# A two-layer attention kernel: low parts of the attention on VectorE, the residual by transposes, and an earlier load of weights

### Which function is being tuned?

```python
# x: (4, 56, 56, 256); _gn: group norm over 32 groups of 8 channels
# layer 0: x = x + attention(_gn(x)) over all 3136 positions of an image, 8 heads of 32
qkv = einsum('bhwc,cd->bhwd', x, w_qkv)   # then softmax(q k^T * scale) v
return einsum('bhwc,cd->bhwd', out, w_proj)
# layer 1: x = x + conv(_gn(x)); attention along each image row, with a sigmoid
f = einsum('bhwc,ck->bhwk', x, Wf) + bf
g = einsum('bhwc,ck->bhwk', x, Wg) + bg
h = einsum('bhwc,co->bhwo', x, Wh) + bh
scores = einsum('bhik,bhjk->bhij', f, g)
out = einsum('bhij,bhjo->bhio', sigmoid(scores), h)
```

### Which lines change?

VectorE does the subtractions for the low parts of the attention, and the zeroing of the pads, both from GpSimd. In VectorE's program the subtraction for chunk s + 1 stands ahead of the residual addition of chunk s. The products of y with the identity get `is_transpose=True`. The weights of layer 1 are asked for at step 0 instead of 3, and split at step 6 and 7 instead of 5 and 6. TensorE's wait for the pads moves from the start to step 9.

```diff
-        att_split_high, att_split = sem("att_split_high", "ACT"), sem("att_split", "POOL")
+        att_split_high, att_split = sem("att_split_high", "ACT"), sem("att_split", "DVE")
...
-        y_added, pads, padded = sem("y_added", "PE"), sem("pads", "POOL"), sem("padded", "POOL")
+        y_added, padded = sem("y_added", "PE"), sem("padded", "DVE")
...
@@ sync @@
-                    if s == 3:
+                    if s == 0:
                         load_rest()
...
@@ tensor, residual(n) @@
                                 last = nc.tensor.matmul(bank_o[e][:, at_cols], pair(y[:, n % YR, ch, e], q),
-                                                        k["ident"][:], start=q == 0 and ch == 0, stop=False)
+                                                        k["ident"][:], start=q == 0 and ch == 0, stop=False,
+                                                        is_transpose=True)
...
-                pe.wait_ge(padded, START + 1)
...
                     if s == BEHIND:
                         pe.wait_ge(w_split, START + 4)
+                        pe.wait_ge(padded, START + 4)
...
@@ scalar @@
-                    if s == 5:
+                    if s == 6:
                         act.wait_ge(w_loaded, START + 16 * 7)
                         nc.scalar.copy(w_high[:, :, FG:], w_all[:, :, FG:]).then_inc(w_split, 1)
...
@@ gpsimd @@
-                def split_att(n):
-                    pool.wait_ge(att_split_high, START + n + 1)
-                    nc.gpsimd.tensor_tensor(att_low[:, n % AR], att[:, n % AR], att_high[:, n % AR].bitcast(F32),
-                                            ALU.subtract).then_inc(att_split, 1)
-
-                for t in (y[:].rearrange("p n h e r t -> p n h (e r) t"), yn_high[:], yn_low[:]):
-                    rows = t.rearrange("p n h r t -> p (n h r) t")
-                    nc.gpsimd.memset(rows[:, :, SIDE:ROW].bitcast(F32), 0.0).then_inc(pads, 1)
-                nc.gpsimd.memset(fg[:, :, :, CW:CW + ROW - SIDE], 0.0).then_inc(pads, 1)
-                split_att(0)
-                pool.wait_ge(pads, START + 4)
-                pool.sem_inc(padded, 1)
...
-                    if s + 1 < N:
-                        split_att(s + 1)
...
@@ vector @@
+                def split_att(n):
+                    dve.wait_ge(att_split_high, START + n + 1)
+                    v.tensor_tensor(att_low[:, n % AR], att[:, n % AR], att_high[:, n % AR].bitcast(F32),
+                                    ALU.subtract).then_inc(att_split, 1)
...
                 split_w(slice(0, FG), 1)
+                split_att(0)
+                for t in (y[:].rearrange("p n h e r t -> p n h (e r) t"), yn_high[:], yn_low[:]):
+                    rows = t.rearrange("p n h r t -> p (n h r) t")
+                    v.memset(rows[:, :, SIDE:ROW].bitcast(F32), 0.0).then_inc(padded, 1)
+                v.memset(fg[:, :, :, CW:CW + ROW - SIDE], 0.0).then_inc(padded, 1)
...
                         gn[b % 2].spread(dve, b // 2)
+                    if s + 1 < N:
+                        split_att(s + 1)
                     if s < N:
                         add_residual(s)
-                    if s == 6:
+                    if s == 7:
                         split_w(slice(FG, WN), 3)
```

### Where does the old version spend its time?

One profiled execution on the slowest core, in us unless ns is written; L12 is line 12 of the kernel. 1 busy time (PEld: TensorE's weight loads), 2 busy tenths in 40 slices (PEclk: granted clock), 3 DMA queues, 4 the chain that ended last, 5 costly groups with the idle time before them and its releaser, 6 DMA issues. The chain is left out here.

```text
span 3099.1 us, 77224 instructions
## 1 busy us (share of the span) xinstructions
PE 2995.5 (97%) x32636; PEld 1415.8 (46%) x32636; DVE 2777.6 (90%) x1999; ACT 2718.4 (88%) x3446; POOL 432.2 (14%) x590
## 2 busy tenths in 40 slices
PE   7998999999999999999999999999999999968999
PEld 6886333333333333333333333333333333327887
DVE  5764999999999999999999999999999999965553
ACT  5555999999999999999999999999999999953443
POOL 2222011111111111111111111111111111123210
PEclk9999999999999999999999999999999999978999
DMA  8878432243323333323432343224322333235422
GB/s 301 308 296 307 127 56 55 58 110 58 59 63 105 53 59 91 78 54 59 102 68 55 53 121 61 47 52 120 59 49 55 53 61 58 42 87 168 132 90 67
DMA packets 144449, 302.08 MB, mean 97 GB/s; under 512 B 19732, under 2 KB 116464, under 8 KB 143088
## 3 DMA queue, kind: packets, MB, share of 16 engines
q1 hardware_dynamic: 119472, 207.72, 19.6%
q0 software_dynamic: 24640, 89.53, 17.9%
HBM read 117.67 MB, written 103.81 MB: 71 GB/s over the span
## 5 line engine op out<-in xcount | busy, mean ns | idle before, releaser
L957 ACT ACTIVATE b_prob<-b_scores 128x448 f32<-128x448 f32 (+1 forms) x2800 | 2379.2, 918 | 19.7 <-PE b_scores L780 16.7
L790 PE MATMUL b_out<-b_prob,b_v_st 128*32 128x448 f32 x11200 | 1342.6, 551 | 0.8 <-ACT b_att L845 0.6
L780 PE MATMUL b_scores<-b_q_st,b_k_st 32*128 32x448 f32 x16800 | 1235.8, 395 | 14.4 <-DMA b_k_st<-k_scratch 11.0
L780 PEld LDWEIGHTS b_scores<-b_q_st,b_k_st 32*128 32x128 f32 x16800 | 694.1, 183 | 1057.5 <-ACT b_prob L957 929.1
L839 DVE TENSOR_TENSOR b_other<-b_other,b_prob 128x1792 f32<-128x1792 f32 x560 | 1130.7, 2019 | 5.9
L839 DVE TENSOR_TENSOR b_total<-b_total,b_prob 128x1792 f32<-128x1792 f32 x560 | 1127.6, 2014 | 0.5 <-ACT b_prob L957 0.5
L790 PEld LDWEIGHTS b_out<-b_prob,b_v_st 128*32 128x32 f32 x11200 | 227.6, 108 | 437.0 <-issue 426.9
L1076 POOL DMA_DIRECT2D b_total<-b_prob x55 | 46.6, 848 | 1223.2 <-ACT b_prob L957 1179.4
L1389 ACT ACTIVATE c_fg<-c_bank,c_bias_fg 32x448 f32<-32x448 f32 x56 | 35.0, 626 | 146.2 <-PE c_bank L242 145.5
L835 DVE TENSOR_TENSOR b_total<-b_prob 128x1792 f32<-128x1792 f32 x56 | 113.1, 2019 | 14.6 <-ACT b_prob L957 14.6
L576 DVE SCALAR_TENSOR_TENSOR a_parts<-a_bank,a_parts 128x448 fp32r<-128x448 f32 x112 | 69.8, 623 | 62.3 <-ACT a_parts L473 62.3
(11 more groups left out here) (141 smaller groups left out, 2081.5 us busy)
## 6 DMA issues: line engine op xcount, KB each, us to landing
b_total<-b_other POOLq DMA_DIRECT2D x55, 896.0 KB, 7.0
q_scratch<-a_parts SPq DMA_DIRECT2D x56, 448.0 KB, 7.3
k_scratch<-a_parts SPq DMA_DIRECT2D x56, 448.0 KB, 7.3
b_q_st<-q_scratch SPq DMA_DIRECT2D x56, 448.0 KB, 3.5
b_total<-b_prob POOLq DMA_DIRECT2D x55, 448.0 KB, 6.6
a_x_in<-in_x SPq DMA_DIRECT2D x28, 448.0 KB, 7.5
xT_scratch<-a_xT SPq DMA_DIRECT2D x4, 3136.0 KB, 10.3
att_scratch<-b_att SPq DMA_DIRECT2D x56, 224.0 KB, 1.9
```

Source lines behind the costliest of these rows:

```text
L780: last = nc.tensor.matmul(scores[:, bank_of(side, h), 0:CW], k_st[g][ks][rows, cols], q_st[rows, slot, qs, :], start=n == 0, stop=n == len ...
L790: last = nc.tensor.matmul(out_ps[h * HD:(h + 1) * HD, 0:CW], v_st[g][:, kt, h * HD:(h + 1) * HD], prob[:, ring, h, :], start=kt == 0, stop ...
L957: nc.scalar.activation(prob[0:m, n % RING, to, :], scores[0:m, of, 0:CW], ACT.Exp, bias=-SHIFT) \
```

### How fast was the old version?

| | |
|---|---|
| time, median of 3 runs (lowest to highest) | 3101.18 us (3100.49 to 3102.91) |
| the profiled execution: its time, its span | 3100.91 us, 3099.1 us |
| part C in the span | from about 2767 us to the end |
| steps 10 to 18 and the like: length of one | 10.1 us (11.5 at the end of an image) |
| last steps, without a projection | 7.7 us |
| VectorE in a step of part C (mean of one, count) | h 0.68 x2, norm 0.51 x2, low part of normed y 1.09, residual addition 0.62 x2, statistics 0.61 x2 (1.14 the two) |
| ScalarE in a step of part C | f and g 0.63 x2, high part of normed y 0.94, sigmoid 0.36, result 0.59 x2 (1.07 the two), high part of attention 0.95 |
| GpSimd in a step of part C | low part of attention 2.12 |

### Faster or slower?

Faster: a run takes 1.3% less time than it did.

The kernel after takes 3060.48 us (median of 4 runs, 3059.24 to 3062.88) against 3102.05 us (3100.49 to 3103.34): a ratio of 0.9867, with a 95% interval of 0.9850 to 0.9884, so 41.6 us faster. The profiled execution took 3060.7 us, its span is 3058.9 us. Parts A and B are the same code in both, and the load that opens part C starts at 2767.16 us before and 2766.91 us after: nearly the whole difference of the profiled executions lies in part C, which went from 331.9 to 292.0 us (from that load to the end of the span).

The account below looks back on a forecast made before the run. The prediction took TensorE to bound the last stage. From 3101 us it took 25 for the residual and 12 for the start and added 1.5 for the low parts: 3065 us, range 3056 to 3079.

Parts of the forecast that it names:

- The residual: Last stage, products of y with the identity: transposes take about 0.9 us off each of 28 steps, 25 us in all.
- The forecast of 0.80: Residual in the last stage: 8 transposes of 128 columns estimated at 0.80 us, from 0.70 us for 112 columns.
- The start: Begin of the last stage: TensorE's waits for first low part and late weights go, 16 us, counted as 12 us.
- the clock: First steps of the last stage: VectorE's clock may be low, one reason to count 12 us instead of 16.
- The late weights: Start of the last stage: TensorE's later wait of 7.19 us behind the late weights should go.
- The loop over ScalarE and VectorE: Steps of the last stage: some 9.3 us with handovers against TensorE's 9.2; charged 1.5 us, mostly at ends of images.
- The strongest objection: Last stage: ScalarE-VectorE loop over 10.5 us a step, VectorE eats the start; about 3109 us, no own chance (slower: 0.04).
- the forecast's "two passes": Residual before the change: 8 products of y with the identity show as 16 records, two passes each, holding TensorE 1.71 us.

Follow-up runs that it names:

- run 28: Not a label of a run: the words are a verb and a count, the first stage having already run 28 subtractions of the same shape on GpSimd.

### Why was the prediction right?

It was 3065 us with a range of 3056 to 3079, and the kernel takes 3060.5. The measured gain of 41.6 us has two parts. About 26 us come from the transposes of the residual: alone in the kernel before they took 25.6 us off (3100.3 to 3074.6 us). The other 13 to 16 us (12.7 in the length of the last stage, 16.0 in the time) come from the start of that stage, where TensorE no longer waits for a late first subtraction and for late weights.

The residual, put at 25 us: right, in size and cause. The products of y with the identity held TensorE for 1.71 us a step in 16 records of the profile, the transposes hold it for 0.79 us in 8. The forecast of 0.80 was scaled from transposes of 112 columns that the first stage already made in 0.70 us. TensorE bounded the step, so 0.92 us off its work took the step from 10.1 to 9.19 us, and 28 x 0.92 = 26 us. With the plain products put back into the changed kernel the step was 10.1 us again, though the subtraction stayed on VectorE, and the kernel took 3082.8 us, 22.3 us more (25.9 us in the length of the last stage, which began 2.9 us sooner there). The Trainium skill says in Perfetto Trace Analysis, section Transposes, that a logical transpose should be issued as a transpose and not as an ordinary matmul; the traces agree, with 0.79 against 1.71 us for eight.

The start, put at 12 us: the direction was right, the size 3.6 us short. The forecast took off both long waits, 16 us, and gave 4 us back because VectorE needs longer than TensorE for each of the first steps and the clock may be low. The scores of the tenth step, the first that come with a residual close behind, start 15.6 us sooner in the last stage (52.0 us into it against 67.6). TensorE's idle time up to there fell by 12.8 us, mostly by three things: it begins 9.1 us sooner in the stage, a wait of 7.19 us is gone, and 3.3 us of new waits for VectorE's residual additions came in. That is close to the 12, though VectorE's first steps came mostly every 3.1 us and not every 3.5: the forecast added mean lengths, and back to back the ends of instructions overlap (two additions of 0.62 us took 1.15 together). The term that was mis-sized is the clock. The same matmuls, 162 records in both, took 36.6 us instead of 39.4, at a mean granted clock of 0.84 instead of 0.72: a gain of 2.8 us where the forecast feared a loss. So a long wait at the start was paid twice, once as idle time and once at the lower clock behind it. Either of the two waits was enough for that: with the weights late again the same records took 39.5 us, and with GpSimd's late begin back 40.0.

Why TensorE waited for GpSimd's first subtraction was not in the forecast, though its sum did not need it. That subtraction makes the low part of the attention from ScalarE's rounded copy. In the kernel before it began 8.4 us after the copy was there, and the forecast had the move to VectorE take this away. With the subtraction put back on GpSimd and only the zeroing of the pads (the zero margins of the tiles) left to VectorE, the kernel took 3061.6 us against 3060.5, with overlapping spreads, and GpSimd began 2.1 us after its input. With the pads on GpSimd too, ahead of the subtraction, it took 3071.0 us and GpSimd began 8.1 us late; with the first subtraction ahead of them, 3061.7 us and 2.6 us late. So most of the late begin hung on the pads standing ahead in GpSimd's program, and of the three parts in the name of the change, moving the subtraction to VectorE is worth about 1 us or nothing.

What GpSimd does in the 11.3 us between the last pad and the subtraction no row shows. The Trainium skill, GPSIMD Engine Reference, section 2.1 Instruction dispatch, tells of a load of code of about 6 us at the first call to a freshly loaded kernel, without an instruction in the profile. No run here shows that this is the cause: the gap is nearly twice as long, the queues that carry instructions moved no packet in it, and the first stage had already run 28 subtractions of the same shape on GpSimd.

The late weights, put at 7.2 us of waiting within the start: with the load put back to its old step the changed kernel took 3065.2 us, 4.7 us more, and its last stage was 6.3 us longer; TensorE stood still 5.0 us there and went on at a granted clock of 0.50, where it had 1.00 before the pause.

The loop over ScalarE and VectorE, in which the low part waits for ScalarE's copy and the residual addition for the low part, put at 9.3 us a step and 1.5 us in all: overrated, because mean lengths were added again. Where it led the chain of waits in the second image it came round every 8.44 us (the sigmoid at 2839.83 and 2848.27 us), under TensorE's 9.19, and it cost TensorE 0.43 us: a pause of 1.52 us at the end of that image instead of 1.09. The strongest objection, a loop of over 10.5 us, was far off. The profiled execution lost another 1.5 us or so there: after that pause the granted clock was 0.63 on the mean from 2858 to 2862 us, where it had been 1.00, and for some 3 us matmuls came every 0.37 us instead of 0.20. Whether the longer pause brought that about is not shown, and the length of the pause alone does not decide it. With the plain residual the clock fell after a pause of 1.09 us in the same place (0.83 and 0.74 in the two next stretches of 4 us), and with the late weights it held after one of 1.50 us.

### What carries over to other kernels?

Count the records of a matmul: a float32 product of y with the identity shows twice, a transpose once, and where TensorE bounds the step that difference goes straight into the time. For the sum of a chain of work on VectorE or ScalarE take the starts of two rounds in the trace, not the sum of mean lengths, which overlap. When a wait of TensorE goes, compare its busy time for the same matmuls too: here 2.8 us of the gain came from the clock. When an engine begins long after its input is there with "issue" as the reason, look at what stands ahead of it in its own program, and try the other order before moving the work to another engine.

### What was not expected of the hardware?

GpSimd's first subtraction of the stage came 8.1 us after its input behind four short zeroings and 2.6 us after it ahead of them, while a later subtraction followed the same zeroings at once. The zeroings are 2.3 us of work and were over 3.2 us before the input was there, so it is not their own length that makes it late. The 2.1 to 2.6 us that are left without them ahead stay unexplained; a later subtraction began 0.1 us after its input.

A float32 product of 128x128 with 128 columns cost 0.214 us (1.71 / 8) in two records, a transpose 0.099 us (0.79 / 8): 2.2 times less. The Trainium skill, FP8 and Floating Point Precision, section TensorE Precision Notes, counts four passes for true float32; the trace shows two records for one product, and no run here tells how many passes stand behind one, so the forecast's "two passes" are two records.

The last stage's begin moved by up to 4.3 us between kernels (2763.5 to 2767.8 us) whose first two stages are the same code. A difference of a few us in a change to one stage is better read from that stage's own length.
